# Macaron block on one core: the second FFN of blocks 0 and 1 placed between two halves of the attention, with two PSUM banks for maxima and four for scores in the second half

## Chip, cores and metric

The kernel runs on one core of one Trainium2 chip. The metric is the time of one execution on the device in microseconds (us); less is better. Three runs of the kernel before took 1068.15, 1069.31 and 1069.47 us, so the median is 1069.31 us.

## The reference, cut to what matters

```python
x = h                                            # (1, 2048, 256) float32
x = x + 0.5 * ffn(layernorm(x))                  # gate, up: 256 -> 2048, down: 2048 -> 256, weights in 4 bits
x = x + attn(layernorm(x))                       # 16 heads of 16, causal
x = x + 0.5 * ffn(layernorm(x))                  # the same weights again

def attn(h):
    q, k, v = h @ Wq.T + bq, h @ Wk.T + bk, h @ Wv.T + bv      # to heads
    scores = where(causal, einsum('bqhd,bkhd->bhqk', q, k) * 16 ** -0.5, min)
    o = einsum('bhqk,bkhd->bqhd', softmax(scores), v)          # softmax subtracts the row's maximum
    return o @ Wo.T + bo

def ffn(x):
    gate, up = x @ Wg.T, x @ Wu.T
    return (gelu_tanh(gate) * up) @ Wd.T
```

The row's maximum matters here: each score is computed twice, once with queries on the partitions to find the maxima of the rows, and once with keys on the partitions for the exponential. The maximum enters the second product as three more contraction rows.

## The kernel before, in words

The 2048 tokens are four blocks of 512 (`NB`). Everything in fp32 is split into a high and a low part (three passes, `PASSES`), so that a gate or up product of one 128-wide slice is six matmuls of 512 columns, and a down product twelve of 256.

**First FFN.** For each block b and slot q of 16, TensorE does gate and up of slice q (`gate_up`, line 653) and down of slice q-2 (`down`, line 674). ScalarE applies gelu (`gelu`, line 1083) and rounds (`high_part`), VectorE multiplies (`product`, line 1356) and subtracts (`low_part`). The projections to q, k and v of block b-1 run in slots 7 to 10 of block b; those of block 3 run inside the first steps of the attention (`LAST_UNITS`, `LAST_ROWS`, lines 272 to 275).

**Attention.** A group is (query block qt, u), u a set of four heads. `groups` (line 158) takes qt 0 and 1 for all u, then qt 2 and 3. A step (g, kb) is one key tile of 128 keys for the four heads of the group: 4(qt+1) steps for each group, 160 in all, of which steps 0 to 47 belong to qt 0 and 1. In the last four steps of a group (the diagonal) only 512, 384, 256 and 128 queries are left. A step is, in TensorE's order (lines 975 to 1003): four scores (`score`, line 740, four matmuls of 32 keys side by side), behind each of them the maxima that the plan puts there (`maxima_behind`, line 241), and then `weigh(d-1)` (line 822), the product of the last step's probabilities with the values. ScalarE does one exponential for each score (line 1207), GpSimd masks the diagonal (line 587).

**Maxima.** There are 640: one for each (group, query tile, key block, head). Each is one product of 128 queries with up to 512 keys into one PSUM bank (`maxima`, line 766) and one reduction of that bank on VectorE (line 1414; on the diagonal line 1417, with the mask). They run ahead of the scores by a plan made by hand: `quota(d)` (line 196) says how many are done by step d, `max_steps` (line 202) puts them on steps and holds each back until its keys have landed, `CUTS` (line 239) spreads a step's maxima over its four scores. 48 of them (`EARLY_SLOTS`, line 220) run in the slots of block 3 of the first FFN. When a group's maxima are complete they are split in three by GpSimd (`split_max`), turned by TensorE (`turn_max`), copied by ScalarE (`copy_max`) and sent by SP's DMA into the group's queries (`max_row`, line 459); the group's first score waits for that.

**PSUM.** Eight banks. In the attention the maxima take banks 0 to 2 in turn (`max_bank`, line 293), the scores 3 to 5 (`score_bank`, line 290), the weighted values 6, turns and gathers 7. A maximum waits until the maximum three before it has been read:

```python
if n >= N_EARLY + N_BRIDGE + MBANKS:
    pe.wait_ge(s["max_read"], n - MBANKS + 1)
```

From step `TAIL` (141) on there are no maxima left: the scores then take banks 2 to 5 and one exponential covers two banks (line 1212).

**Second FFN.** After step 159: 64 slots for blocks 0 to 3 as in the first (`gate_up2`, `down2`, lines 892 and 909). Its input needs the output projection: turning the heads of a block (`turn_heads`, line 858), projecting (`project_heads`, line 872), adding to x (`join`), normalising (`variance2`, `norm2`) and turning again (`turn2`, line 885). For blocks 0 and 1 the heads are projected in steps 142 to 151, for blocks 2 and 3 in slots 2 to 4 of the second FFN; the input of block 0 is turned in step 155.

**SP's queue** issues every DMA in program order: stores and reloads of q, k and v, the rows of maxima, loads of keys by the step that frees their slot (`keys_free`, line 171), and the output.

Of the kernel before, what the change touches and what calls it, by code (L numbers as in the profile page):

```python
# [5 lines left out]
F32 = mybir.dt.float32  # L6
# [19 lines left out]
PL = 2  # L26
# [26 lines left out]
def build_program(nc, h, Wq, bq, Wk, bk, Wv, bv, Wo, bo, gW, gS, uW, uS, dW, dS, out):  # L53
# [6 lines left out]
    with outer:  # L60
# [67 lines left out]
        def program(s, t):  # L128
# [29 lines left out]
            groups = [(qt, u) for half in range(2) for u in range(NH // NHQ) for qt in (2 * half, 2 * half + 1)]  # L158
# [3 lines left out]
            begin = [next(d for d, e in enumerate(steps) if e[0] == g) for g in range(NG_A)] + [NS]  # L162


            loads = [(n, c) for n in range(NG_A // 2) for c in range(groups[2 * n + 1][0] + 1)]

            def key_load(g, c):

                return loads.index((g // 2, c))

            def keys_free(r):

                if r < KSLOTS:
                    return 0 if r < 3 else 7
                n, c = loads[r - KSLOTS]
                return begin[2 * n + 1] + SUB * (c + 1)

            def queries_free(g):

                return (0, 0, 0, 7)[g] if g < QSLOTS else begin[g - QSLOTS + 1]  # L180

            def chunk_order(n):


                first, second = ([(g, c) for c in range(groups[g][0] + 1)] for g in (2 * n, 2 * n + 1))
                return first[:2] + second[:1] + first[2:] + second[1:] if n > NHQ else first + second

            chunks = [(g, i, c) for n in range(NG_A // 2) for g, c in chunk_order(n) for i in range(SUB)]
            EARLY = 2
            N_EARLY = NHQ * sum(1 for g, _, _ in chunks if g < EARLY)  # L190
# [3 lines left out]
            N_BRIDGE = sum(BRIDGE.values())  # L194

            def quota(d):

                if d < 14:
                    return (0, 0, 0, 0, 2, 5, 8, 12, 16, 22, 29, 36, 42, 48)[d]
                return 48 + (d - 13) * 208 // 43 if d < 56 else 256 + (d - 56) * 4  # L200

            def max_steps():

                at = [-2] * N_EARLY
                for n in range(N_EARLY, NHQ * len(chunks)):
                    g, _, c = chunks[n // NHQ]
                    d = next(d for d in range(NS) if quota(d) > n - N_EARLY)
                    ready = [keys_free(key_load(g, c)) + 2] if key_load(g, c) >= 3 else []
                    ready += [queries_free(g) + 2] if g >= 3 else []
# [6 lines left out]
            turn_at = [-2, 1] + [max_end[g] + 2 for g in range(EARLY, NG_A)]  # L216
            assert all(turn_at[g] < begin[g] for g in range(1, NG_A))


            EARLY_SLOTS = {1: 6, 2: 6, 3: 6, 4: 6, 11: 5, 12: 5, 13: 5, 14: 5, 15: 4}  # L220
            EARLY_TURNS = {4: 0}
            early, early_at = [], {}
            for q in range(NQ):
                mine = []
                for k in range(EARLY_SLOTS.get(q, 0)):
                    mine.append(len(early))
                    early.append(("max", sum(1 for u in early if u[0] == "max")))
                early_at[q] = [mine[0:2], mine[2:4], mine[4:]]
                if q in EARLY_TURNS:
                    early_at[q][2].append(len(early))  # L230
                    early.append(("turn", EARLY_TURNS[q]))
            assert sum(1 for u in early if u[0] == "max") == N_EARLY
            early_use = {u: n for n, u in enumerate(early)}
# [15 lines left out]
            def ended(d):  # L249
                return steps[d][0] if d == NS - 1 or steps[d + 1][0] != steps[d][0] else None  # L250

            def gathered(d):
# [3 lines left out]
                return ended(d - 2) if 7 < d < NS else None  # L256

            def x_numbers():

                n, turns, gathers = 0, {}, {}  # L260
                for d in range(-2, NS):
                    for g in turned(d):
                        turns[g] = n
                        n += 1
                    if gathered(d) is not None:
# [1436 lines left out]
```

## Time and profile before

| what | value |
|---|---|
| median of three runs | 1069.31 us |
| the profiled execution, first to last instruction | 1068.1 us |
| TensorE busy | 1021.9 us (96%) |
| VectorE busy | 690.3 us (65%) |
| ScalarE busy | 561.5 us (53%) |
| GpSimd busy | 95.5 us (9%) |
| TensorE's granted clock, mean | 0.995 of full speed |
| chain that ended last, share of TensorE / VectorE | 78% / 14% |

A time of a kernel is a run's own; the profile is of one execution, 1.2 us under the median. Matmuls are pipelined and their ends are modelled, so a busy TensorE is not one at its peak; idle time is read from what an engine waited for.

### The profile page before, as it was taken

How to read it: one execution, taken by the hardware profiler on the slowest of the kernel's cores; microseconds unless marked ns; L12 is line 12 of the kernel's file. 1: busy time of each engine (PE TensorE's matmuls, PEld its weight loads, DVE VectorE, ACT ScalarE, POOL GpSimd, SP SyncE). 2: the span in 40 equal slices, each digit the busy share in tenths (PEclk: the TensorE clock that was granted, in tenths of full speed). 3: DMA queues.
4: the chain of work that ended last, by engine and by line, in shares of the span. 5: the costliest groups of instructions: out<-in, count | busy, mean ns of one | idle time of the engine just before them, and what ended most of it. 6: DMA issues, size and time to landing. Idle time of an engine off the chain costs nothing.

```text
span 1068.1 us, 24258 instructions
## 1 busy us (share of the span) xinstructions
PE 1021.9 (96%) x9952; PEld 702.1 (66%) x9952; DVE 690.3 (65%) x1593; ACT 561.5 (53%) x1038; POOL 95.5 (9%) x337
## 2 busy tenths in 40 slices
PE   5999999999999788999999999999999999999998
PEld 4888888887787433333344444443468888888887
DVE  7986544445557588899989988986335344343333
ACT  6754443442443656666777777777643324243232
POOL 0000000000001135322101111011010000000000
PEclk9999999999999999999999999999999999999999
DMA  7000040043031461222012021010000000000000
GB/s 204 2 27 9 9 130 1 10 130 69 22 109 45 122 164 52 63 61 57 17 42 57 18 61 37 23 23 3 2 1 1 1 20 1 1 21 1 20 1 20
DMA packets 85184, 44.23 MB, mean 41 GB/s; under 512 B 47954, under 2 KB 85074, under 8 KB 85074
## 3 DMA queue, kind: packets, MB, share of 16 engines
q1 hardware_dynamic: 85074, 42.69, 15.2%
q8 instruction: 78, 1.28, 0.5%
q14 instruction: 32, 0.26, 0.1%
HBM read 25.63 MB, written 16.78 MB: 40 GB/s over the span
## 4 chain that ended last, share of the span: by engine, by line
PE 78%; DVE 14%; issue 2%; ACT 2%; POOL 1%; DMA 1%; SPq 0%; ACTq 0%; DVEq 0%; POOLq 0%
PE psum L903 17%; PE psum L668 15%; DVE attn_part_max L1414 9%; PE psum L762 8%; PE psum L920 8%; PE psum L683 8%; PE psum L834 7%; PE psum L789 7%; PE psum L715 2%; DVE attn_junk L1417 1%; PE psum L879 1%; PE psum L727 1%; PE psum L123 1%; ACT attn_prob L1212 1%; PE psum L846 1%
## 5 line engine op out<-in xcount | busy, mean ns | idle before, releaser
L1207 ACT ACTIVATE attn_prob<-psum 128x512 f32<-128x512 f32 (+3 forms) x564 | 264.6, 539 | 111.6 <-PE psum L762 109.4
L1414 DVE TENSOR_REDUCE attn_part_max<-psum 128x1 f32<-128x512 f32 x384 | 234.8, 684 | 5.2 <-PE psum L785 2.3
L668 PE MATMUL psum<-ffn_xt,all_w_hi 128*128 128x512 f32 x512 | 166.6, 407 | 0.0
L834 PE MATMUL psum<-attn_prob,attn_vals 128*32 128x512 f32 (+3 forms) x1280 | 145.6, 529 | 2.7 <-POOL attn_prob L587 2.4
L1417 DVE CUSTOM_DVE_ANT_0 attn_junk<-psum,attn_mask 128x128 bf16<-128x128 f32 (+3 forms) x256 | 114.5, 489 | 34.2 <-PE psum L789 25.4
L1520 DVE TENSOR_TENSOR ffn_act_out<-ffn_act_out,psum 128x512 f32<-128x512 f32 x64 | 44.1, 689 | 111.8 <-ACT ffn_act_out L1248 111.6
L1248 ACT ACTIVATE ffn_act_out<-psum 128x512 f32<-128x512 f32 x64 | 38.3, 598 | 129.9 <-PE psum L903 129.9
L668 PEld LDWEIGHTS psum<-ffn_xt,all_w_hi 128*128 128x128 f32 x512 | 91.8, 190 | 17.4 <-issue 0.3
L683 PE MATMUL psum<-all_w_hi,ffn_inner 128*128 128x256 f32 x512 | 102.4, 284 | 0.1
L668 PE MATMUL psum<-ffn_xt,all_w_lo 128*128 128x512 f32 x256 | 101.6, 397 | 0.0
L920 PE MATMUL psum<-all_w_hi,ffn_inner 128*128 128x256 f32 x512 | 100.3, 280 | 0.1
L587 POOL TENSOR_SCALAR_AFFINE_SELECT attn_prob<-attn_prob 128x128 f32<-128x128 f32 x256 | 71.1, 294 | 321.9 <-ACT attn_prob L1207 282.2
L1087 ACT ACTIVATE ffn_act_out<-psum 128x512 f32<-128x512 f32 x64 | 38.3, 598 | 99.4 <-PE psum L668 99.2
L1353 DVE TENSOR_TENSOR ffn_inner<-ffn_act_out,ffn_inner 128x512 fp32r<-128x512 f32 x64 | 44.2, 691 | 71.6 <-ACT ffn_inner L1093 71.4
L683 PEld LDWEIGHTS psum<-all_w_hi,ffn_inner 128*128 128x128 f32 x512 | 83.1, 189 | 2.6 <-issue 0.4
L920 PEld LDWEIGHTS psum<-all_w_hi,ffn_inner 128*128 128x128 f32 x512 | 82.4, 188 | 2.8 <-DVE ffn_inner L1515 0.3
L903 PE MATMUL psum<-ffn_xt_even,all_w_hi 128*128 128x512 f32 x256 | 80.6, 396 | 0.0
L903 PE MATMUL psum<-ffn_xt_odd,all_w_hi 128*128 128x512 f32 x256 | 80.5, 395 | 0.0
L1515 DVE TENSOR_TENSOR ffn_inner<-ffn_act_out,ffn_inner 128x512 fp32r<-128x512 f32 x64 | 44.3, 692 | 52.1 <-ACT ffn_inner L1254 52.1
L683 PE MATMUL psum<-all_w_lo,ffn_inner 128*128 128x256 f32 x256 | 71.8, 280 | 0.0
L920 PE MATMUL psum<-all_w_lo,ffn_inner 128*128 128x256 f32 x256 | 71.5, 279 | 0.0
L1254 ACT ACTIVATE ffn_inner<-ffn_act_out 128x512 fp32r<-128x512 f32 x64 | 40.6, 634 | 52.9 <-PE psum L920 52.2
(154 smaller groups left out, 1652.3 us busy)
## 6 DMA issues: line engine op xcount, KB each, us to landing
qk_rows<-qkv_parts SPq DMA_DIRECT2D x16, 384.0 KB, 2.5
qk_rows<-qkv_parts SPq DMA_DIRECT2D x16, 256.0 KB, 3.0
attn_q_early<-qk_rows SPq DMA_DIRECT2D x8, 384.0 KB, 3.7
attn_k_early<-qk_rows SPq DMA_DIRECT2D x8, 384.0 KB, 4.8
attn_vals<-v_rows SPq DMA_DIRECT2D x48, 64.0 KB, 4.1
attn_k<-qk_rows SPq DMA_DIRECT2D x8, 384.0 KB, 3.7
attn_q<-qk_rows SPq DMA_DIRECT2D x8, 384.0 KB, 3.5
attn_k_late<-qk_rows SPq DMA_DIRECT2D x8, 384.0 KB, 3.7
```

The source lines that it names most:

```text
L587: nc.gpsimd.affine_select(out=tile, in_=tile, compare_op=ALU.is_ge, fill=0.0, base=0, pattern=[[1, P]], channel_multiplier=-1).then_inc(s[ ...
L668: last = nc.tensor.matmul(psum[:, 2 * m + q % 2, :], w_part[a][:, 3 * g + m, pl, o:o + P], xt[:, b % 2, c, pl, :], start=(n == 0), stop=(n ...
L683: last = nc.tensor.matmul(psum[:, ACC + i // 2, (i % 2) * H:(i % 2 + 1) * H], inner[:, a, q % 2, i * P:(i + 1) * P], w_part[e][:, 3 * (c / ...
L762: last = nc.tensor.matmul(psum[r:r + 32, score_bank(n), at:BT], keys(key_load(g, c))[part, j, o * P + r:o * P + r + 32], queries(g)[part, ...
L789: last = nc.tensor.matmul(psum[k:k + 32, max_bank(n), 0:cols], queries(g)[0:KR, hd, i * P + k:i * P + k + 32], keys(r)[0:KR, hd, 0:cols], ...
L834: last = nc.tensor.matmul(psum[32 * hd:32 * hd + 32, O0, at:BT], vals[:, r % KSLOTS * SUB + kb % SUB, VALUES_AT[hd]:VALUES_AT[hd] + 32], p ...
L903: last = nc.tensor.matmul(psum[:, 2 * m + q % 2, :], w_part[a][:, 3 * g + m, pl, o:o + P], xt2[b % 2][:, c, pl, :], start=(n == 0), stop=( ...
L920: last = nc.tensor.matmul(psum[:, ACC + i // 2, (i % 2) * H:(i % 2 + 1) * H], inner2[:, a, q % 2, i * P:(i + 1) * P], w_part[e][:, 3 * (c ...
L1207: nc.scalar.activation(prob[:, n % PRING, at:BT], psum[:, score_bank(n), at:BT], ACT.Exp).then_inc(s["exp"], 1)
L1414: nc.vector.tensor_reduce(to, psum[:, bank, :], AX.X, ALU.max).then_inc(s["max_read"], 1)
L1417: nc.vector.tensor_tensor_reduce(out=junk[:, hd % 2, 0:cols], in0=psum[:, bank, 0:cols], in1=mask[:, BT - cols:BT], scale=1.0, scalar=STAR ...
L1515: nc.vector.tensor_tensor(inner2[:, 1, k % 2, :], act_out2[:, k % 2, :], as_f32(inner2[:, 0, k % 2, :]), ALU.subtract).then_inc(t["inner_l ...
```

## The change

`groups` puts the groups of qt 0 and 1 in another order (qt 0 of two sets of heads, then qt 1 of the same). The attention is cut at step 48 (`SPLIT`): the first half (qt 0 and 1) is followed by the second FFN of blocks 0 and 1, then the second half (qt 2 and 3), then the second FFN of blocks 2 and 3. The 640 maxima are placed anew: 67 in slots of blocks 2 and 3 of the first FFN (before: 48 in block 3), 125 in steps 4 to 36 (3 or 4 a step from step 5 on; before: 212 in steps 4 to 47, mostly 5 a step), 127 in slots of the second FFN of blocks 0 and 1 (4 or 5 a slot; before: none), 321 in steps 50 to 137 (3 or 4 a step; before: 380 in steps 48 to 140). Steps 37 to 47 and 138 to 159 have none.

In the first half PSUM is used as before, with paired exponentials in its steps without maxima. In the second half the scores have banks 2 to 5 from its first step on and every exponential covers two banks; the maxima have banks 0 and 1, and each waits for the one two before it. The output projection of block 0 moves to steps 39 and 42, its turn to 46; block 1's heads go into slots 1 and 2 behind the first half, block 2's into steps 148 to 156, block 3's into slots 1 and 2 behind the second half. SBUF is laid out anew (one more pair of slots for queries and for keys early, less scratch for DMA descriptors), the gather of a half's last group comes behind the first gate and up, and SP's order of loads follows.

```diff
-            groups = [(qt, u) for half in range(2) for u in range(NH // NHQ) for qt in (2 * half, 2 * half + 1)]
+            groups = [(0, 0), (0, 1), (1, 0), (1, 1), (0, 2), (0, 3), (1, 2), (1, 3)]
+            NG_H = len(groups)
+            groups += [(qt, u) for u in range(NH // NHQ) for qt in (2, 3)]
...
+            SPLIT = begin[NG_H]
+            HALVES = ((0, SPLIT), (SPLIT, NS))
...
+            EARLY_SLOTS = {(2, 0): 4, (2, 1): 4, (2, 2): 2, (2, 3): 2, (2, 4): 2, (2, 13): 6, (2, 14): 6, (2, 15): 6,
+                           (3, 0): 4, (3, 1): 4, (3, 2): 3, (3, 3): 2, (3, 4): 2,
+                           (3, 11): 4, (3, 12): 4, (3, 13): 4, (3, 14): 4, (3, 15): 4}
...
+            MID_SLOTS = {(0, 4): 5, (0, 5): 4, (0, 6): 5, (0, 7): 4, (0, 8): 5}
+            MID_SLOTS |= {(0, q): 5 for q in range(11, NQ)} | {(1, q): 4 if q == 2 else 5 for q in range(NQ)}
+            MID_TURNS = {(1, 3): NG_H}
...
-                if d < 14:
-                    return (0, 0, 0, 0, 2, 5, 8, 12, 16, 22, 29, 36, 42, 48)[d]
-                return 48 + (d - 13) * 208 // 43 if d < 56 else 256 + (d - 56) * 4
+                if d < 8:
+                    return (0, 0, 0, 0, 2, 5, 8, 12)[d]
+                return 12 + (d - 7) * (N_HALF - N_EARLY - 12) // 29
+
+            def late_quota(d):
+                whole, first = NHQ * len(chunks) - LATE, 2 * 32 - (N_MID - 112)
+                return (d - 49) * first // 16 if d < 66 else first + (d - 65) * (whole - first) // 72
...
-            WEIGHT_STEP, TURN_STEP = 141, 155
-            HEADS_STEP, SUM_STEP = {142: 0, 148: 1}, {146: 0, 151: 1}
-            HEADS_SLOT = {0: 2, 3: 3}
+            WEIGHT_STEP = 38
+            HEADS_STEP, SUM_STEP, TURN_STEP = {39: 0, 148: 2}, {42: 0, 151: 2}, {46: 0, 156: 2}
+            HEADS_SLOT = 1
...
-            TAIL = max(max_at) + 1
+            TAILS = (max(a for a in max_at if a < SPLIT) + 1, SPLIT)
...
             def score_bank(n):
-                return S0 + n % SBANKS if n < 4 * TAIL else 2 + (n - 4 * TAIL) % TAIL_BANKS
+                h = half_of(n // 4)
+                if n < 4 * TAILS[h]:
+                    return S0 + (n - 4 * HALVES[h][0]) % SBANKS
+                return 2 + (n - 4 * TAILS[h]) % TAIL_BANKS
...
             def max_bank(n):
                 if n < N_EARLY:
-                    return 4 + early_use["max", n] % 2
-                return (2, X0)[n % 2] if n < N_EARLY + N_BRIDGE else M0 + n % MBANKS
+                    return 4 + early_place["max", n] % 2
+                if n < N_EARLY + N_BRIDGE:
+                    return (2, X0)[(n - N_EARLY) % 2]
+                if N_HALF <= n < LATE:
+                    return 4 + mid_place["max", n] % 2
+                return M0 + (n % 2 if n >= LATE else n % MBANKS)
...
-                            if n >= N_EARLY + N_BRIDGE + MBANKS:
+                            bridge = N_EARLY + N_BRIDGE
+                            if bridge + MBANKS <= n < N_HALF:
                                 pe.wait_ge(s["max_read"], n - MBANKS + 1)
+                            elif n >= LATE + 2:
+                                pe.wait_ge(s["max_read"], n - 1)
...
+                        def slot_step(work, u):
+
+                            kind, n = work[u]
+                            if u >= 2:
+                                kind_2, n_2 = work[u - 2]
+                                if kind_2 == "max":
+                                    pe.wait_ge(s["max_read"], n_2 + 1)
+                                else:
+                                    pe.wait_ge(s["x_free"], turn_use[n_2] + 1)
+                            if kind == "max":
+                                maxima(n)
+                            else:
+                                turn_max(n)
...
+                        def second_ffn(first):
+                            for b in (first, first + 1):
+                                pe.wait_ge(t["xt_lo"], b + 1)
+                                for q in range(NQ):
+                                    work = mid_at[b, q] if first == 0 else ((), (), ())
+                                    for u in work[0]:
+                                        mid_step(u)
+                                    gate_up2(b, q, 0)
+                                    for u in work[1]:
+                                        mid_step(u)
+                                    gate_up2(b, q, 1)
+                                    if b == first and q == 0:
+                                        gather(NG_H * (first // 2 + 1) - 1)
...
+                                    for u in work[2]:
+                                        mid_step(u)
+                                    if q >= 2:
+                                        down2(b, q - 2)
...
+                        for half, (first, end) in enumerate(HALVES):
+                            attend(first, end)
+                            second_ffn(2 * half)
```

## Rows read from the trace of the kernel before

**Rows 1.** The page: busy time of each engine; VectorE's reads of full maxima.

```profile
PE 1021.9 (96%) x9952; PEld 702.1 (66%) x9952; DVE 690.3 (65%) x1593; ACT 561.5 (53%) x1038; POOL 95.5 (9%) x337
...
L1414 DVE TENSOR_REDUCE attn_part_max<-psum 128x1 f32<-128x512 f32 x384 | 234.8, 684 | 5.2 <-PE psum L785 2.3
```

**Rows 2.** Busy time by stage: window, its length, engines, clock, DMA share, GB/s.

```profile
377.00:496.00 119.00, 107.99 (x1814) 45.63 (x1810) 109.28 (x325) 73.63 (x174) 46.02 (x144) 1.00 0.30 71
496.00:737.00 241.00, 236.77 (x3808) 99.35 (x3799) 219.77 (x521) 183.92 (x386) 33.09 (x127) 1.00 0.15 35
737.00:785.00 48.00, 43.59 (x535) 20.40 (x528) 17.36 (x40) 32.97 (x42) 7.60 (x29) 1.00 0.01 2
785.00:1068.00 283.00, 279.61 (x1624) 244.31 (x1623) 112.06 (x190) 92.49 (x143) 0.00 (x0) 1.00 0.03 8
```

**Rows 3.** Timeline of ScalarE: gelus of slots 13 to 15 of block 3; of the second FFN.

```profile
328.24 0.60 ACT L1087 ACTIVATE ffn_act_out<-psum 128x512 f32<-128x512 f32 x1 [2.51 <-PE psum L668]
...
333.19 0.60 ACT L1087 ACTIVATE ffn_act_out<-psum 128x512 f32<-128x512 f32 x1 [2.73 <-PE psum L668]
...
338.45 0.60 ACT L1087 ACTIVATE ffn_act_out<-psum 128x512 f32<-128x512 f32 x1 [2.99 <-PE psum L668]
...
869.21 0.60 ACT L1248 ACTIVATE ffn_act_out<-psum 128x512 f32<-128x512 f32 x1 [2.10 <-PE psum L903]
...
873.41 0.60 ACT L1248 ACTIVATE ffn_act_out<-psum 128x512 f32<-128x512 f32 x1 [2.10 <-PE psum L903]
```

**Rows 4.** Timeline of VectorE: a run of reads of maxima back to back.

```profile
502.31 11.81 DVE L1414 TENSOR_REDUCE attn_part_max<-psum 128x1 f32<-128x512 f32 x19
```

**Rows 5.** Timeline of ScalarE: exponentials (start, us): step 48, steady steps, steps without maxima.

```profile
495.75 1.57 ACT L1207 ACTIVATE attn_prob<-psum 128x512 f32<-128x512 f32 x3 [0.97 <-PE psum L762]
...
578.57 2.06 ACT L1207 ACTIVATE attn_prob<-psum 128x512 f32<-128x512 f32 x4 [0.54 <-PE psum L762]
581.18 2.07 ACT L1207 ACTIVATE attn_prob<-psum 128x512 f32<-128x512 f32 x4 [0.54 <-PE psum L762]
...
752.57 3.77 ACT L1212 ACTIVATE attn_prob<-psum 128x1024 f32<-128x1024 f32 x4 [3.04 <-PE psum L762]
```

**Rows 6.** Timeline of TensorE and VectorE in two steady steps of four maxima.

```profile
540.18 0.39 PE L789 MATMUL psum<-attn_k_early,attn_q 96*32 96x512 bf16 x4
...
541.37 0.10 PEld L789 LDWEIGHTS psum<-attn_k_early,attn_q 96*32 96x32 bf16 x4 [0.15 <-DVE attn_part_max L1414]
541.49 0.39 PE L789 MATMUL psum<-attn_k_early,attn_q 96*32 96x512 bf16 x4
541.71 1.03 PE L834 MATMUL psum<-attn_prob,attn_vals 128*32 128x512 f32 x8
...
542.57 0.39 PE L762 MATMUL psum<-attn_q_early,attn_k 99*32 99x512 bf16 x4
...
542.78 0.39 PE L789 MATMUL psum<-attn_k_early,attn_q 96*32 96x512 bf16 x4
...
543.29 3.23 DVE L1414 TENSOR_REDUCE attn_part_max<-psum 128x1 f32<-128x512 f32 x5 [0.19 <-PE psum L789]
```

**Rows 7.** Timeline of TensorE: its longest wait for a maximum's bank in block 3.

```profile
262.10 0.81 PE L785 MATMUL psum<-attn_k_early,attn_q_early 96*128 96x384 bf16 x2 [2.13 <-DVE attn_part_max L1417]
```

**Rows 8.** Timeline of TensorE: output projection, end of the attention, first gate product.

```profile
748.75 3.14 PE L879 MATMUL psum<-proj_wt_o,proj_ot_even 128*128 128x256 f32 x24
...
774.36 1.23 PE L123 MATMUL psum<-all_ident,ffn_xb 128*128 128x128 f32 x8
...
781.09 0.71 PE L762 MATMUL psum<-attn_q,attn_k_late 99*32 99x128 bf16 x16
...
784.74 0.47 PE L903 MATMUL psum<-ffn_xt_even,all_w_hi 128*128 128x512 f32 x1
```

**Rows 9.** Timeline of TensorE: a group's first score behind its row of maxima.

```profile
402.37 0.40 PE L762 MATMUL psum<-attn_q,attn_k 99*32 99x512 bf16 x4 [1.07 <-DMA attn_q<-attn_max_rows]
```

**Rows 10.** Busy time by window, as rows 2: where the granted clock fell.

```profile
370.00:380.00 10.00, 7.68 (x96) 3.21 (x96) 7.21 (x24) 6.31 (x12) 1.18 (x4) 0.83 0.85 243
```

More of the change, by code:

```diff
@@ L178, in queries_free, with loads_before @@
+            def loads_before(r):
+                return [e for e in range(r) if key_slot(e) == key_slot(r)]
+            def keys_free(r):
+                before = loads_before(r)
+                if not before:
+                    return 0 if r < 4 else 7
+                half, u, c = loads[before[-1]]
+                return begin[groups.index((2 * half + 1, u))] + SUB * (c + 1)
             def queries_free(g):
-                return (0, 0, 0, 7)[g] if g < QSLOTS else begin[g - QSLOTS + 1]
+                return 0 if g < QSLOTS else begin[g - QSLOTS + 1]
@@ L182, in chunk_order @@
             def chunk_order(n):
                 first, second = ([(g, c) for c in range(groups[g][0] + 1)] for g in (2 * n, 2 * n + 1))
[L186 to L190, printed above, removed]
+                return first[:2] + second[:2] + first[2:] + second[2:] if n > NHQ else first + second
@@ new lines, in program, with slot_work @@
+            EARLY_TURNS = {(3, 0): 0, (3, 1): 1}
+            N_EARLY = sum(EARLY_SLOTS.values())
+            EARLY = 3
+            MID_SLOTS = {(0, 4): 5, (0, 5): 4, (0, 6): 5, (0, 7): 4, (0, 8): 5}
+            MID_SLOTS |= {(0, q): 5 for q in range(11, NQ)} | {(1, q): 4 if q == 2 else 5 for q in range(NQ)}
+            MID_TURNS = {(1, 3): NG_H}
+            N_MID = sum(MID_SLOTS.values())
+            def slot_work(slots, turns, first):
+                work, at = [], {}
+                for b in range(NB):
+                    for q in range(NQ):
+                        mine = []
+                        for _ in range(slots.get((b, q), 0)):
+                            mine.append(len(work))
+                            work.append(("max", first))
+                            first += 1
+                        at[b, q] = [mine[0:2], mine[2:4], mine[4:]]
+                        if (b, q) in turns:
+                            at[b, q][2].append(len(work))
+                            work.append(("turn", turns[b, q]))
+                return work, at
@@ L215, in program @@
             max_end = [max_at[NHQ * ends[g] + NHQ - 1] for g in range(NG_A)]
-            turn_at = [-2, 1] + [max_end[g] + 2 for g in range(EARLY, NG_A)]
-            assert all(turn_at[g] < begin[g] for g in range(1, NG_A))
[L220 to L233, printed above, removed]
+            turn_at = [{-2: 1, -1: SPLIT + 1}.get(max_end[g], max_end[g] + 2) for g in range(NG_A)]
+            for g in EARLY_TURNS.values():
+                turn_at[g] = -2
+            for g in MID_TURNS.values():
+                turn_at[g] = -1
+            assert all(turn_at[g] < begin[g] for g in range(1, NG_A))
             def turned(d):
@@ L743, in score @@
                             n = 4 * d + j
+                            h = half_of(d)
                             if kb == 0 and j == 0:
@@ L1664, in build_program @@
+                        for half, (first, end) in enumerate(HALVES):
+                            attend(first, end)
+                            second_ffn(2 * half)
         NORM = "aggr var std rstd xb "
```

652 lines of the change are left out of this document (356 added, 296 removed).

## Prediction

> **What bounds the kernel now.** I read the page first. TensorE is busy 1021.9 of 1068.1 us and no other engine comes near [rows 1], so the time is TensorE's work plus its waits. The busy time by stage says where those lie [rows 2]. In the second FFN they are nil: with gelus 4.20 us apart [rows 3] nothing can be gained there. In steps 8 to 47 (stage 377:496) VectorE is busy 109.28 of 119 us; these steps carry 200 of the 640 maxima, mostly five each, and VectorE sets their pace. In steps 48 to 140 (stage 496:737) TensorE is busy 236.77 of 241 us.
>
> The timelines give prices of a step of full width. Five full maxima cost VectorE five reads at 11.81 / 19 = 0.62 us [rows 4], 3.1 us; with four the step is 581.18 - 578.57 = 2.61 us [rows 5]. The four-maxima step is TensorE's: eight products 0.22 us apart, and 0.86 us for the weighing (541.71 to 542.57) [rows 6]. Without maxima two such steps are four paired exponentials, 3.77 us [rows 5], so about 1.85 us a step, now ScalarE's pace.
>
> The profiled execution is 1.2 us under the median of the runs; the sum is made against its 1068.1 us, and 1.2 is added at the end.
>
> **The change part by part.**
>
> *Maxima in the middle FFN.* 127 maxima go into slots that have no slack on TensorE. Their price is in block 3 of the first FFN: the last two slots with maxima take 4.95 and 5.26 us (328.24, 333.19, 338.45) against 4.20 [rows 3]. That is 1.81 us for ten maxima with 2816 columns; at 2.4 GHz the columns are 1.17 us, so each maximum also costs 0.063 us. The 127 have 95 x 512 + 32 x 320 = 58,880 columns: 24.5 + 8.0 = 32.5 us. Bounds: 24.5 if the extra is hidden; 40 if VectorE's other work (additions, statistics, norms in slots 2, 5 and 7) stops TensorE as it did in block 3, by 2.13 us [rows 7]. In a plain slot it doesn't: five reads and two products need about 4.5 us of a slot of 5.5. I take 33.
>
> *Early maxima.* 19 more, with 6656 columns: 2.8 + 1.2 us, and one more turn of maxima, 0.2. They stand thinner at slots 2 to 4, where the 2.13 us wait was [rows 7], so I take back 1.7: +2.5 (bounds -1 and +5).
>
> *First half.* Steps 8 to 47 now take 118.5 us, to 495.75 [rows 2, 5]. Steps 8 to 36 will have 113 maxima, four a step, which is under VectorE's pace. Priced like stage 496:737, 241 / 93 = 2.59 us a step [rows 2], 29 steps are 75; more of them are narrow and more maxima are on the diagonal, so I take 70.5. Steps 37 to 47 have none. Stage 737:785 had 19 such steps in 48 us [rows 2] with two projections of heads (3.1 us each), three turns (1.2 each) and the turn of the weights (half as long) [rows 8], 10.5 in all: 2.0 us a bare step. Eleven are 22, with one projection, two turns and the weights 28. The turn for block 0 comes in step 46, and the split behind it (two passes of VectorE over two banks) has only two narrow steps to hide under: +2. Steps 0 to 7 hold narrower scores: -1.5. Together 70.5 + 30 against 118.5, and -1.5: -19.5. Bounds -26 and -13.
>
> *Second half, work.* Now 495.75 to 784.74, 289.0 us [rows 5, 8]. 59 maxima leave: eight were fifth ones (3.1 - 2.6 = 0.5 each), the others 0.22: -15. One projection of heads, one turn and the weights' turn leave: -5. The last gather now stands behind a gate product: -0.6. Paired exponentials buy nothing while TensorE sets the pace: ScalarE sits idle 0.54 us in each four-maxima step [rows 5].
>
> *Second half, the banks.* Here the change adds a wait. With three banks, the fourth maximum of a step already waits for the first one's bank: issued 540.18, weights released at 541.37 by VectorE, next issue 541.49, a round trip of 1.31 us that just fits [rows 6]. With two banks the third waits for the first, the fourth for the second. Walk one step from its first maximum's issue: a read starts 0.51 later (542.78 to 543.29) [rows 6]; reads follow at 0.62 and last 0.68 [rows 1]. The third maximum issues at 1.31; the second's read ends at 0.51 + 0.62 + 0.68 = 1.81, the fourth issues 0.12 later (541.37 to 541.49) at 1.93; then 0.22, the weighing 0.86, the next score 0.22: 3.23 us instead of 2.61. TensorE takes its work in order, so weighing and scores queue behind the waiting maximum, and VectorE idles while TensorE weighs. With three maxima: 1.31 + 0.22 + 0.86 + 0.44 = 2.83 instead of 2.61 - 0.22 = 2.39. By the plan, steps 50 to 137 hold 24 steps of full width with four full maxima (0.62 each), 20 with three (0.44), 26 with diagonal ones (the same walk with reads of 0.2 to 0.6 us gives 0.2 to 0.7; 0.45), and 18 narrow ones (0.25): 14.9 + 8.8 + 11.7 + 4.5 = 40. Bounds 25 (if the plan's uneven steps let a bank free itself in the weighing) and 49. No step of before shows two banks, so this is the least certain term. Take 39. The second half: -15 - 5 - 0.6 + 39 = +18.
>
> *One more passage each way.* From the last full score work to the first gate product the end took 784.74 - 781.09 - 0.7 = 3 us [rows 8]; the attention's second start costs 0.5. +3.5 (bounds 1 and 6).
>
> *Queues at nothing.* SP's queue now has block 0's output ahead of group 8's row of maxima: that output is added in slot 2 of block 1, the row is copied in slot 3, and its first score is twelve slots away. GpSimd's masks and splits keep their order. If a load came late, its maxima would wait in TensorE's order, as the row below.
>
> *Rows of maxima.* Groups 6, 7 and 14 get their turn two steps or one ahead of their first score; one such group waited 1.07 us [rows 9]: +1.
>
> Sum: 33 + 2.5 - 19.5 + 18 + 3.5 + 1 = +38.5. 1068.1 + 38.5 + 1.2 = 1107.8; I say 1107.
>
> **A rule weighed.** ScalarE's four single exponentials take 2.07 us, two pairs about 1.85, so pairing saves 0.22 us a step. In stage 496:737 ScalarE is busy 183.92 of 241 us [rows 2]: not the bound. The Trainium skill (Perfetto Trace Analysis, Optimizing Scalar/DVE Operations) says that grouping operations into larger ones raises throughput where the engine is saturated. By that rule, taken alone, the second half would gain; the trace says that its condition isn't met.
>
> **Rivals.**
> *A. Two banks suffice.* The reads hide between the products and the 39 us don't come: 1068. For it: VectorE's reads, 4 x 0.62 = 2.48, fit in 2.61 if never starved. Against: the measured round trip of 1.31 us. It decides once the added wait in a four-maxima step is under 0.1 us.
> *B. ScalarE sets the second half's pace and pairing frees it.* Then the wait of A doesn't decide, and 0.22 us x 96 steps come off besides: 1068 - 21 = 1047, faster. It decides if exponentials end the wait ahead of most scores. Some weight loads do wait for them, but the matmuls behind these follow at 0.22 us without a gap [rows 6]. Little chance.
> *C. The clock falls.* It fell to half for a short stretch in 370:380 (mean 0.83), costing 1.7 us [rows 10], yet stayed at 1.00 through 377:496, where TensorE waited 11 of 119 us [rows 2]. If the new regular waits bring one such fall in each 10 us of the second half, that is 30 x 1.7 = 51 us: 1158. The Trainium skill (TensorE: Matmul & The Clock Gate, A second HAM failure mode: psum-queue depth-cycling) describes such oscillation when TensorE idles briefly while cycling through banks. Here the trace speaks against it.
> *D. The middle FFN breaks up.* Maxima in order with VectorE's products delay inner products: 0.5 us in each of 26 slots, +13: 1120.
>
> **How the numbers follow.** Forecast 0.75 (own range 1090 to 1122, from the bounds above, which won't all fall one way); A 0.10, spread around 1068 (0.05 faster, 0.02 same, 0.03 slower); B 0.03; C 0.04; D 0.08. 0.2% (2.1 us) is about what a measurement of this kernel tells from no change. Faster 0.08, same 0.02, slower 0.90. The range 1082 to 1123 leaves out most of A, B and C and the forecast's tails.
>
> **What would show it.** Right: steps of four full maxima 3.2 us apart in the second half, TensorE's weight loads for maxima waiting for VectorE twice a step, VectorE idle beside them; middle slots of 5.4 to 5.5 us; steps 8 to 47 about 101 us. Wrong: steps of 2.6 us there (A), ScalarE without gaps (B), a clock row under 1.00 (C), middle slots over 6 us (D).

## The result, and the profile after

The changed kernel took 1096.07 us (median of four runs, 1093.83 to 1097.95) against 1069.39 us in the runs beside it: a ratio of 1.0247 (95% interval 1.0230 to 1.0263), slower by 27 us. Forecast were 1107, in a range of 1082 to 1123. The profiled execution has a span of 1094.2 us; the one of before had 1068.1.

The page shows where the idle time stands: one of VectorE's reads of full maxima lasts as long as before (685 and 684 ns), but VectorE now sits 59.7 us idle ahead of them instead of 5.2 [rows 1], waiting for TensorE's products of maxima (line 887).

```profile
PE 1032.2 (94%) x9514; PEld 694.8 (63%) x9514; DVE 700.5 (64%) x1605; ACT 546.5 (50%) x828; POOL 96.0 (9%) x337
...
L1557 DVE TENSOR_REDUCE attn_part_max<-psum 128x1 f32<-128x512 f32 x384 | 243.9, 685 | 59.7 <-PE psum L887 42.6
```

The cuts between the stages are in two timelines: ScalarE's exponentials (lines 1343 and 1348) and TensorE's first gate products (line 1020).

```profile
375.92 2.31 ACT L1343 ACTIVATE attn_prob<-psum 128x512 f32<-128x512 f32 x4 [1.49 <-PE psum L857]
...
647.94 2.91 ACT L1348 ACTIVATE attn_prob<-psum 128x1024 f32<-128x1024 f32 x3
```

```profile
479.15 0.74 PE L1020 MATMUL psum<-ffn_xt_even,all_w_hi 128*128 128x512 f32 x2 [0.17 <-DVE ffn_xt_even L1654]
...
645.92 1.05 PE L857 MATMUL psum<-attn_q_early,attn_k_early 99*32 99x512 bf16 x16
...
950.62 0.73 PE L1020 MATMUL psum<-ffn_xt_even,all_w_hi 128*128 128x512 f32 x2
```

The table takes its stretches from these starts and from [rows 5, 8]. After the change, the first part of the second FFN (the middle FFN) lasts from the gate product at 479.15 to the first exponential of step 48, the second part from the gate product at 950.62 to the end.

| stretch | before | after | change |
|---|---|---|---|
| to the first exponential of step 8 | 377.3 | 375.9 | -1.4 |
| step 8 to step 48 (after: to the first gate product) | 118.5 | 103.2 | -15.3 |
| both parts of the second FFN | 283.4 | 168.8 + 143.6 | +29.0 |
| second half of the attention | 289.0 | 302.7 | +13.7 |

The sum is +26.0; the two spans differ by 26.1. The windows of middle FFN and second half say what kind of time it is (columns as in [rows 2]): in the first TensorE is busy 167.69 of 169 us, in the second it waits 21 of 253 us, where stage 496:737 of before waited 4 of 241 [rows 2]. The granted clock was 1.00 and 0.99 in them. The hundredth is one fall at the start of the second half, to 0.50 (the 1.2 GHz level) in the third window below; TensorE had just stood still for 2.06 us (646.97 to 649.02), behind ScalarE's table load in the row under it.

```profile
479.00:648.00 169.00, 167.69 (x957) 132.32 (x957) 125.92 (x251) 47.36 (x74) 1.65 (x8) 1.00 0.04 12
648.00:901.00 253.00, 231.60 (x3456) 85.18 (x3460) 190.59 (x439) 168.50 (x192) 29.75 (x116) 0.99 0.12 30
650.10:653.50 3.40, 3.40 (x28) 1.08 (x24) 0.00 (x0) 1.93 (x3) 0.00 (x0) 0.50 0.02 4
```

```profile
646.65 1.28 ACT L1348 ACT_TABLE_LOAD   x1 [3.11 <-PE psum L857]
```

One step of four full maxima in the second half (rows of the timeline of TensorE and VectorE; line 857 are scores, 887 maxima, 948 the weighing):

```profile
741.35 0.39 PE L887 MATMUL psum<-attn_k_late,attn_q_early 96*32 96x512 bf16 x4
...
741.79 0.39 PE L887 MATMUL psum<-attn_k_late,attn_q_early 96*32 96x512 bf16 x4
...
741.80 2.49 DVE L1557 TENSOR_REDUCE attn_part_max<-psum 128x1 f32<-128x512 f32 x4 [0.60 <-PE psum L887]
...
742.54 0.10 PEld L887 LDWEIGHTS psum<-attn_k_late,attn_q_early 96*32 96x32 bf16 x4 [0.64 <-DVE attn_part_max L1557]
...
743.14 0.10 PEld L887 LDWEIGHTS psum<-attn_k_late,attn_q_early 96*32 96x32 bf16 x4 [0.48 <-DVE attn_part_max L1557]
743.14 0.40 PE L887 MATMUL psum<-attn_k_late,attn_q_early 96*32 96x512 bf16 x4
...
743.37 1.03 PE L948 MATMUL psum<-attn_prob,attn_vals 128*32 128x512 f32 x8
...
744.45 0.39 PE L887 MATMUL psum<-attn_k_early,attn_q_early 96*32 96x512 bf16 x4
```

In these rows the third maximum goes out 1.19 us after the first (742.54 - 741.35), the fourth 0.60 us behind it, each when VectorE gives the bank back; then comes the weighing, in which VectorE has nothing to read and idles 0.60 us. From first maximum to first maximum it is 3.10 us (3.09 in most such steps).

### The profile page after: what moved, and what is told of

It reads as the page before. It is cut to its first block, busy times and chain, and to the rows that moved or that the text cites. A ratio compares the mean times of both kernels' runs of the same rounds, so it can differ in the third digit from the quotient of the medians.

```text
span 1094.2 us, 23298 instructions
## 1 busy us (share of the span) xinstructions
PE 1032.2 (94%) x9514; PEld 694.8 (63%) x9514; DVE 700.5 (64%) x1605; ACT 546.5 (50%) x828; POOL 96.0 (9%) x337
## 4 chain that ended last, share of the span: by engine, by line
PE 78%; DVE 10%; issue 3%; ACT 3%; DMA 2%; POOL 1%; SPq 1%; ACTq 0%; DVEq 0%; POOLq 0%
PE psum L1020 16%; PE psum L763 14%; PE psum L948 9%; PE psum L1039 8%; PE psum L778 8%; PE psum L887 7%; PE psum L857 6%; DVE attn_part_max L1557 5%; PE psum L883 3%; ACT attn_prob L1348 2%; PE psum L810 2%; PE psum L123 1%; PE psum L995 1%; PE psum L822 1%; DMA qk_rows<-qkv_parts 1%
## 5 line engine op out<-in xcount | busy, mean ns | idle before, releaser
L1557 DVE TENSOR_REDUCE attn_part_max<-psum 128x1 f32<-128x512 f32 x384 | 243.9, 685 | 59.7 <-PE psum L887 42.6
L1348 ACT ACTIVATE attn_prob<-psum 128x1024 f32<-128x1024 f32 (+2 forms) x246 | 219.2, 919 | 106.0 <-PE psum L857 103.9
L1560 DVE CUSTOM_DVE_ANT_0 attn_junk<-psum,attn_mask 128x128 bf16<-128x128 f32 (+3 forms) x256 | 117.2, 489 | 49.4 <-PE psum L887 32.1
L1039 PE MATMUL psum<-all_w_hi,ffn_inner 128*128 128x256 f32 x512 | 103.8, 287 | 0.2
L778 PE MATMUL psum<-all_w_hi,ffn_inner 128*128 128x256 f32 x512 | 101.5, 282 | 0.3 <-DVE all_x L1508 0.2
L677 POOL TENSOR_SCALAR_AFFINE_SELECT attn_prob<-attn_prob 128x128 f32<-128x128 f32 x256 | 70.5, 297 | 265.2 <-ACT attn_prob L1348 196.7
L1496 DVE TENSOR_TENSOR ffn_inner<-ffn_act_out,ffn_inner 128x512 fp32r<-128x512 f32 x64 | 44.1, 689 | 65.9 <-ACT ffn_inner L1227 65.6
L1020 PE MATMUL psum<-ffn_xt_odd,all_w_hi 128*128 128x512 f32 x256 | 86.0, 417 | 0.0
L1020 PE MATMUL psum<-ffn_xt_even,all_w_hi 128*128 128x512 f32 x256 | 84.3, 411 | 0.2 <-DVE ffn_xt_even L1654 0.2
L1343 ACT ACTIVATE attn_prob<-psum 128x512 f32<-128x512 f32 (+3 forms) x148 | 64.2, 501 | 31.8 <-PE psum L857 30.9
```

What stands on the lines that cost most here:

```text
L677: nc.gpsimd.affine_select(out=tile, in_=tile, compare_op=ALU.is_ge, fill=0.0, base=0, pattern=[[1, P]], channel_multiplier=-1).then_inc(s[ ...
L778: last = nc.tensor.matmul(psum[:, ACC + i // 2, (i % 2) * H:(i % 2 + 1) * H], inner[:, a, q % 2, i * P:(i + 1) * P], w_part[e][:, 3 * (c / ...
L1020: last = nc.tensor.matmul(psum[:, 2 * m + q % 2, :], w_part[a][:, 3 * g + m, pl, o:o + P], xt2[b % 2][:, c, pl, :], start=(n == 0), stop=( ...
L1039: last = nc.tensor.matmul(psum[:, ACC + i // 2, (i % 2) * H:(i % 2 + 1) * H], inner2[:, a, q % 2, i * P:(i + 1) * P], w_part[e][:, 3 * (c ...
L1343: nc.scalar.activation(prob[:, n % PRING, at:BT], psum[:, score_bank(n), at:BT], ACT.Exp).then_inc(s["exp"], 1)
L1348: nc.scalar.activation(prob[:, n % PRING:n % PRING + 2, at:BT], psum[:, bank:bank + 2, at:BT], ACT.Exp).then_inc(s["exp"], 2)
```

## The experiments

### Three banks for maxima again, and three for scores

```diff
-            TAILS = (max(a for a in max_at if a < SPLIT) + 1, SPLIT)
+            TAILS = (max(a for a in max_at if a < SPLIT) + 1, max(max_at) + 1)
...
-                return M0 + (n % 2 if n >= LATE else n % MBANKS)
+                return M0 + n % MBANKS
...
-                            elif n >= LATE + 2:
-                                pe.wait_ge(s["max_read"], n - 1)
+                            elif n >= LATE + MBANKS:
+                                pe.wait_ge(s["max_read"], n - MBANKS + 1)
```

> The changed kernel with one thing undone: in the second half of the attention the maxima have three banks (0 to 2) and the scores three (3 to 5) with single exponentials, as before the change; the split of the attention and the middle FFN stay. Theory (two banks for maxima make TensorE wait for VectorE's reads twice a step): the step of four full maxima goes from 3.09 back to 2.61 us, the second half from 304 to about 268 us, the whole to about 1060 us (1055 to 1066), under both kernels. Rival A (two banks suffice, the loss is elsewhere): no change, 1096. Rival B (pairing frees ScalarE): slower than 1096.

Measured: 1063.71 us, ratio to before 0.9948 (0.9930 to 0.9966). With the split of the banks undone, the change is a gain of 6 us instead of a loss. This run gives back the third bank and takes away the paired exponentials; e4 below tells the two apart. The timeline of its exponentials has the step back at 730.12 - 727.50 = 2.62 us:

```profile
727.50 2.06 ACT L1343 ACTIVATE attn_prob<-psum 128x512 f32<-128x512 f32 x4 [0.23 <-PE psum L857]
730.12 1.09 ACT L1343 ACTIVATE attn_prob<-psum 128x512 f32<-128x512 f32 x2 [0.55 <-PE psum L857]
```

### Two banks alone, in the kernel before

```diff
             def max_bank(n):
+                if n >= TWO_FROM:
+                    return M0 + n % 2
...
+                            if n in (TWO_FROM, TWO_FROM + 1):
+                                pe.wait_ge(s["max_read"], n)
+                            elif n > TWO_FROM:
+                                pe.wait_ge(s["max_read"], n - 1)
```

> The kernel before with the two banks alone: from step 48 on its maxima use banks 0 and 1 in turn and each waits for the one two before it; scores, exponentials, order and plan stay. Theory: the steps 48 to 140 get longer by up to 0.48 us each (3.09 against 2.61 us), 93 steps, some narrow: +30 to +44, about 1107 us. If two banks cost only beside the changed kernel's other edits: 1069.

Measured: 1107.25 us, ratio 1.0353 (1.0337 to 1.0368): +37.7 us. Its timeline of TensorE repeats the step of the changed kernel, third maximum 1.19 us after the first (559.67 - 558.48), next step 3.09 us after this one:

```profile
558.48 0.39 PE L797 MATMUL psum<-attn_k_early,attn_q 96*32 96x512 bf16 x4
...
559.67 0.40 PE L797 MATMUL psum<-attn_k_early,attn_q 96*32 96x512 bf16 x4
...
561.57 0.39 PE L797 MATMUL psum<-attn_k_early,attn_q 96*32 96x512 bf16 x4
```

### What pairing is worth

The edit is the first and not the others of e1, with its wait for the last reads: two banks for maxima, three for scores.

> The changed kernel with two banks for maxima, but three banks for scores and single exponentials in the second half's steps with maxima, so that bank 2 stands idle: the worth of the paired exponential alone. Theory: ScalarE is not the bound at 3.09 us a step, so 1094 to 1099 us. Rival B (pairing buys ScalarE's time): +0.2 us in each of 88 steps, 1114 us.

Measured: 1094.44 us (1092.89 to 1095.03), 1.6 us under the changed kernel, which is within the spread of its runs. Pairing buys nothing at this pace; what it would be worth beside three banks for maxima was not run, as it needs a ninth bank. Against e1 only the banks of the maxima differ: 1094.44 - 1063.71 = 30.7 us is their price. Step by step in the two traces (steps 50 to 137, 30.0 us): 24 steps of four full maxima cost 0.44 us each, 20 of three 0.23, 26 with maxima on the diagonal 0.25, 18 narrow ones 0.46.

### The weighing moved as a whole: a theory that fell

```diff
                                 for j in range(4):
+                                    if first and j == 2 and d > first:
+                                        weigh(d - 1)
                                     score(d, j)
...
-                                if d > first:
+                                if d > first and not first:
                                     weigh(d - 1)
```

> The changed kernel with the same two banks, but in the second half the weighing of the last step stands between the second and the third score instead of behind the fourth. Theory: VectorE now reads the first two maxima while TensorE weighs, so only one wait of a step is left bare; by the same walk as in the prediction, with the measured 3.09 us as its start, a step takes about 2.8 us, -0.2 to -0.25 in each of some 88 steps: about 1077 us (1072 to 1085). Rival (TensorE only waits later, for exponentials): within 3 us of 1096.

Measured: 1135.22 us, ratio 1.0611 (1.0595 to 1.0627), 39 us slower than the changed kernel; neither theory had that. The step of four maxima stayed at 3.09 us. The walk behind the expectation had counted one step and not the next: moved as a whole, the weighing still parts one run of four maxima from another; the step is only turned round. And it now stands close behind the exponentials that it needs. The waits show that cost (engine, line, what for: us in total, times, longest); in the changed kernel the same row is 4.7 us:

```profile
PEld psum L948 <- ACT attn_prob L1350: 54.5, 62, 1.9
```

Steps of three maxima took 2.90 us instead of 2.71, and in the steps without maxima (138 to 159) 62.9 us instead of 46.8. There the granted clock fell as well, to a mean of 0.91. It was 0.50 in 940:945, and in 930:935 before that TensorE had been busy 2.00 of 5 us:

```profile
922.00:980.00 58.00, 44.06 (x505) 17.84 (x498) 11.21 (x37) 35.90 (x41) 5.59 (x22) 0.91 0.01 1
```

How much of those 16 us is the clock and how much the waits was not told apart.

### The weighing in halves: by heads, then by queries

```diff
+                                    if first and j == 1 and d > first:
+                                        weigh(d - 1, range(0, 2))
...
-                                    weigh(d - 1)
+                                    weigh(d - 1, range(2, 4) if first else range(NHQ))
```

> The changed kernel with the same two banks, but in the second half each weighing is cut in two: heads 0 and 1 behind the second score's maximum, heads 2 and 3 at the end of the step as now. Moving the weighing as a whole only turned the step round: the four maxima still followed each other with one score between. Cut in two it puts 0.43 us of work between the second and the third maximum. Theory (round trip of a bank 1.19 us, reads 0.62 us apart): the third maximum then finds its bank free and the fourth waits 0.1 us: a step of four takes about 2.75 us instead of 3.09, one of three 2.5 instead of 2.7; 20 to 25 us less, about 1073 us. Rival (the wait is not made by what stands between the maxima): 1093 to 1099.

Measured: 1120.52 us, ratio 1.0467 (1.0452 to 1.0482): a miss, with steps of four at 3.08 us. TensorE's timeline shows what a half is. It has two heads and two passes; the first pass begins at 743.94, the second at 744.38:

```profile
743.94 0.60 PE L948 MATMUL psum<-attn_prob,attn_vals 128*32 128x512 f32 x2
744.04 0.38 PE L857 MATMUL psum<-attn_q_more,attn_k_more 99*32 99x512 bf16 x2
...
744.38 0.59 PE L948 MATMUL psum<-attn_prob,attn_vals 128*32 128x512 f32 x2
...
745.00 0.10 PEld L887 LDWEIGHTS psum<-attn_k_late,attn_q_early 96*32 96x32 bf16 x4 [0.52 <-DVE attn_part_max L1560]
```

Two heads take 0.44 us a pass, and four heads take 0.43 (the whole weighing 0.86 [rows 6]): products of 32 columns of weights lie side by side, so leaving two out saves nothing. The next score starts beside them (744.04), and so the half doesn't part the maxima: TensorE still waits for VectorE's read at 745.00. How these pieces add up to 3.08 was not worked out. Of the 24 us over the changed kernel, 10 lie in steps 138 to 159 (56.8 instead of 46.8 us, with a granted clock of 0.91 over 58 us), as in e3.

The cut by queries is this, on the kernel of e4:

> The kernel with two banks and single exponentials (e4, 1094.4 us), with each weighing of full width in the second half's steps with maxima cut in two by queries: queries 0 to 255 of all four heads behind the second score's maximum, queries 256 to 511 at the end of the step. Cut by heads (e6) a half took as long as the whole, since the four heads' products lie side by side in TensorE; cut by queries a half should take 0.43 us. Theory (as for e6, now with 0.43 us between the second and the third maximum): a step of four full maxima takes about 2.75 us instead of 3.09, one of three 2.5; about 1077 us (1070 to 1084). Rival (the weighing's first half waits for the last step's fourth exponential, as in e3, and that gives the gain back): 1090 to 1100.

```diff
+                                    if j == 1 and halved(d - 1, first):
+                                        weigh(d - 1, 0, BT // 2)
...
-                                    weigh(d - 1)
+                                    weigh(d - 1, BT // 2 if halved(d - 1, first) else 0)
```

Measured: 1074.23 us, ratio 1.0048 (1.0033 to 1.0063), 20.2 us under its base e4. Its output lacks the first key tile's share for queries 0 to 255 of each group of the second half (inferred from the edit and from e12, where nothing is missing): the start flag of the product for queries 256 to 511 took it away. The version with the whole sum:

> As e10, but the first key tile of a group is weighed whole (its products carry the flag that starts the sum in the bank; in e10 the second half's start took the first half's products with it, so that they were missing in the output). Theory: 8 of the 62 cut steps are whole again, at most 0.3 us each: 1075 to 1078 us, with all of the sum in the output.

Measured: 1074.24 us, ratio 1.0046 (1.0030 to 1.0062). Steps of four took 2.67 us and of three 2.39, still with two banks. TensorE's timeline shows the halves of 0.43 us between the maxima, and the next score right behind each:

```profile
736.98 0.39 PE L887 MATMUL psum<-attn_k_early,attn_q_early 96*32 96x512 bf16 x4
737.20 0.61 PE L948 MATMUL psum<-attn_prob,attn_vals 128*32 128x256 f32 x8
737.63 0.39 PE L857 MATMUL psum<-attn_q_more,attn_k_early 99*32 99x512 bf16 x4
```

So the price of two banks is not the banks as such but that only one score stands between second and third maximum; two thirds of the 30.7 us (20.2) come back by work put there.

### What the round trip is made of

```diff
-                                nc.vector.tensor_reduce(to, psum[:, bank, :], AX.X, ALU.max).then_inc(s["max_read"], 1)
+                                nc.vector.tensor_reduce(to, psum[:, bank, 0:32 if n >= LATE else BT], AX.X, ALU.max
+                                                        ).then_inc(s["max_read"], 1)
```

> The changed kernel, in which VectorE reads 32 columns instead of 512 of each maximum off the diagonal in the second half; the values are wrong, as most keys are left out, the products are whole. Theory (the price of two banks is the round trip: 0.45 us to the start of the read, 0.6 us of read, 0.12 us back): the read falls to 0.1 us, the round trip to about 0.7 us, under the 0.88 us in which TensorE comes to the third maximum by itself; the step of four goes to 2.61 us, the whole to about 1076 us (1070 to 1080). If the hand-over and not the read makes the price: over 1088.

Measured: 1069.61 us, ratio 1.0005 (0.9995 to 1.0015), 26.5 us less; steps of four full maxima 2.61 us. VectorE leaves most keys out of these maxima. More came off than the 20 us expected, since the 18 narrow steps gained 0.51 us each as well. The read fell to 0.19 us, the round trip to 0.77 (738.47 to 739.24):

```profile
738.47 0.47 PE L887 MATMUL psum<-attn_k_early,attn_q_early 96*32 96x512 bf16 x4
...
738.99 0.19 DVE L1557 TENSOR_REDUCE attn_part_max<-psum 128x1 f32<-128x32 f32 x1 [1.05 <-PE psum L887]
...
739.24 0.47 PE L887 MATMUL psum<-attn_k_early,attn_q_early 96*32 96x512 bf16 x4
```

### The price of a maximum in the middle FFN

e5 cuts product and read of the 127 middle maxima to 32 columns and so leaves most keys out, e8 does it in the read alone.

```diff
+                            if N_HALF <= n < LATE:
+                                cols = 32
...
-                                nc.vector.tensor_reduce(to, psum[:, bank, :], AX.X, ALU.max).then_inc(s["max_read"], 1)
+                                nc.vector.tensor_reduce(to, psum[:, bank, 0:32 if N_HALF <= n < LATE else BT], AX.X,
+                                                        ALU.max).then_inc(s["max_read"], 1)
```

> The changed kernel with the 127 maxima of the middle FFN cut to 32 columns, in the product and in VectorE's reading of it; their values are wrong, as most keys are left out of them. Theory (a maximum costs its columns in a slot that TensorE fills; 0.222 us measured for five of full width in a slot of 5.31 us, of which 0.19 to 0.21 us are columns): slots of five go from 5.31 to about 4.3 us, the whole by -24 to -26 us, about 1071 us. By the 0.063 us fixed cost of the prediction: slots of 4.5 us, -21 us, 1075. If VectorE's order sets the pace of these slots (rival D): they stay above 4.8 us, over 1083.

> The changed kernel with the middle maxima's products whole, but VectorE reads 32 columns of each; their values are wrong, as most keys are left out. Theory (VectorE's reads lie beside TensorE's work in the middle slots): 1093 to 1097 us. Rival D (the reads hold the slots up): 1080 or less.

Measured: e5 1079.02 us (ratio 1.0095, 1.0073 to 1.0117), 17 us less and not 24; e8 1094.54 us (1.0227, 1.0213 to 1.0241), nearly the changed kernel. VectorE's reads hide. A slot of five takes 517.34 - 512.03 = 5.31 us between the gelus of the changed kernel:

```profile
512.03 0.60 ACT L1384 ACTIVATE ffn_act_out<-psum 128x512 f32<-128x512 f32 x1 [2.47 <-PE psum L1020]
...
517.34 0.60 ACT L1384 ACTIVATE ffn_act_out<-psum 128x512 f32<-128x512 f32 x1 [1.37 <-PE psum L1020]
```

and 4.62 in e5, not 4.3. The timeline of TensorE in e5 shows where the rest is: two narrow maxima (line 885) take 0.06 us, but the two gate products right behind them take 0.54 us (511.87 to 512.41), where two others take 0.46 (512.65 to 513.11).

```profile
511.81 0.22 PE L885 MATMUL psum<-attn_k_more,attn_q_early 96*128 96x32 bf16 x2
511.87 0.70 PE L1022 MATMUL psum<-ffn_xt_even,all_w_hi 128*128 128x512 f32 x2
512.41 0.40 PE L1022 MATMUL psum<-ffn_xt_even,all_w_lo 128*128 128x512 f32 x1
512.65 0.62 PE L1022 MATMUL psum<-ffn_xt_even,all_w_hi 128*128 128x512 f32 x2
513.11 0.39 PE L1022 MATMUL psum<-ffn_xt_even,all_w_lo 128*128 128x512 f32 x1
```

### Less in the middle, and another order of banks in the tail

> The kernel with three banks in the second half (e1) and 15 maxima moved from the last three middle slots (0.222 us each) into steps 50 to 65, which then carry four instead of three: 0.15 us each by steps of 2.61 and 2.46 us. Theory (a maximum's price is much the same wherever TensorE sets the pace): -1 to 0 us against e1, about 1063 us. If its place mattered much (middle slots dear): -3 us or more.

Measured: 1064.03 us, ratio 0.9942 (0.9929 to 0.9954); e1 had 0.9948. In its trace the middle became 3.4 us shorter and steps 48 to 66 3.6 us longer: 0.23 us for each of 15 maxima in either place; the 0.15 us of the expectation, from two kinds of steady steps, was too low.

```diff
-                return 2 + (n - 4 * TAILS[h]) % TAIL_BANKS
+                return 2 + (n - 4 * TAILS[h] + 2) % TAIL_BANKS
...
-                            if n == 4 * TAILS[h]:
+                            if n == 4 * TAILS[h] + 2:
```

> The kernel with three banks in the second half (e1), and in the stretches without maxima (steps 37 to 47 and 138 to 159) the first pair of scores takes banks 4 and 5 and the second pair 2 and 3, so that the score that waits for the last maxima to be read is the third and not the first. Theory: in e1 the first score of step 138 waits 0.57 us for them while ScalarE has nothing to do, and the stretch behind it goes at ScalarE's pace, so 0.5 to 1 us of each passage comes off: -1 to -2 us against e1, about 1062 us. Rival (the pairs' own exponentials take it back): 1063.5 or more.

Measured: 1063.98 us, ratio 0.9956 (0.9940 to 0.9972). No gain: in the profiled executions its second half was 0.7 us shorter than e1's and steps 0 to 47 1.8 us longer, which the edit doesn't explain. The fastest version that computes the reference is e1 (e9 and e13 are no different from it): 6 us under before.

## Why the prediction came out as it did

**The banks, +39.** The step that decided the sign was right in kind: 3.23 and 2.83 us were forecast for steps of four and three maxima, 3.09 and 2.71 came. The term was too large, 30.7 us measured by e4 against e1 (with single exponentials on both sides). Three things were mis-sized. The round trip is 1.19 us and not 1.31, the read starting 0.45 us behind the product (741.80) and not 0.51: in [rows 6] the weights were released 1.19 us after the issue too (540.18 to 541.37), and the 0.12 us from there to the product, counted as part of the way back, were the score ahead of it; after the change load and product begin together (743.14). With the measured issues at 1.19 and 1.79 the same walk gives 1.79 + 0.22 + 0.86 + 0.22 = 3.09 us. Without the wait three maxima take 2.46 us (e1), not the 2.39 that was subtracted. And of the 26 diagonal steps each cost 0.25, not 0.45; the narrow ones cost more than thought, 0.46 against 0.25.

**Maxima in the middle FFN, +33.** Slot by slot against the late blocks it was +26.3, or 0.207 us a maximum. The 58,880 columns at 2.4 GHz were 24.5, the lower bound; the fixed 0.063 us was the error. It was worked out from the last two slots of block 3 [rows 3], where ten maxima cost 0.64 us more than their columns; in a middle slot five full ones cost 5.31 - 4.20 = 1.11 us, 0.04 more than theirs. What makes the two early slots dearer wasn't tried. Rival D fell (e8, and slots of 5.31 us).

**One more passage, +3.5.** From last full score work to gate product it was 2.65 us (476.50 to 479.15, forecast 3), but the second start took 2.0 us (645.92 to 647.94) instead of 0.5: ScalarE loads its table for exponentials there, 1.28 us (646.65). The sum of both FFN parts, +29.0, holds it.

**First half, -19.5, and early maxima, +2.5.** Steps 8 to 47 with the passage were forecast at -18 + 3 = -15 and came at -15.3. That this fits is luck: steps 8 to 36 took about 75 us and not 70.5 (the first exponential of step 37 starts at 451.07), and from there to the gate product it was 28 us and not 28 + 2 + 3 = 33, so two misses of nearly 5 us cancel. Up to step 8 the forecast was 2.5 - 1.5 = +1.0, measured -1.4, in two parts: the thinner early slots gave back more of the stall in block 3 [rows 7] than the 1.7 us counted (between two gelus around it 9.62 us became 5.79), and steps 0 to 7 less than 1.5 (33.9 to 33.3 us).

**Second half.** Forecast +18 and +1 for the rows of maxima, measured +13.7; the banks' term was 8.3 us too large, and 3 us were lost elsewhere. About 1.7 us (an estimate: half the clock over 3.4 us) are the fall of the clock at 650.10. The other 1.3 are step 66, where TensorE waits for a load of keys and values, in e1 too:

```profile
693.27 1.91 SPq L535 DMA_DIRECT2D attn_vals<-v_rows  x1
...
697.48 0.24 PE L887 MATMUL psum<-attn_k_early,attn_q_more 96*32 96x128 bf16 x4 [1.64 <-issue]
```

The profile names no releaser, but the last of that load's three transfers, issued at 693.27, landed at 697.38, 0.10 us ahead of the product; in e1 it landed at 691.54 and the product began at 691.63. So "queues at nothing" was wrong by this wait. That clock and load make up the 3 us supposes that the -15, -5 and -0.6 of the prediction held; they were not measured apart. Ahead of step 132 the first score of a group waits for its row of maxima, the +1 of the prediction:

```profile
884.44 0.10 PEld L857 LDWEIGHTS psum<-attn_q_more,attn_k_early 99*32 99x32 bf16 x4 [1.42 <-DMA attn_q_more<-attn_max_rows]
```

**The rule weighed, and rivals A, B, C.** ScalarE was not the bound: singles are no slower than pairs (e4), so B fell. The Trainium skill's sentence on grouping (Perfetto Trace Analysis, Optimizing Scalar/DVE Operations) holds only where the engine is saturated. Here ScalarE was busy 168.50 of 253 us in the second half, and pairing gained nothing, which agrees. A fell with e1 and e2. C's regular falls didn't come: the clock was 0.99 over the second half, with one fall of 3.4 us, after the stop at the table load and before the first of the regular waits, and 1.00 in 654:901, where these waits are. Longer falls came in e3 and e6, to 0.91 over 58 us, both in steps without maxima.

The terms that were too large lay on one side: 8.3 us in the banks, 6.7 in the middle FFN, 2.4 up to step 8. Against them stand the 3 us of load and clock in the second half and some 2 around the passages. That is the way from +38.5 to +26.0.

## What to carry to other kernels

Before giving a buffer away, walk a whole period in the engine's own order, round into the next: issue, start of the read, the read, hand-back, and what the issuing engine has to do meanwhile. Here a ring of two came near a ring of three (steps of 2.67 against 2.61 us) only when such work lay between the second and the third use; the block of work moved as a whole merely turned the period round, and it helped when cut in two along its moving columns. And a grouping that frees an engine which already idles cannot pay for a bank that the critical path was using.

## What was not expected of the hardware

Two products of 32 weight columns took as long as four (0.44 and 0.43 us a pass, e6), so a half of such work must be cut along the moving side. A product of 32 moving columns of a maximum cost (4.62 - 4.20) / 5 = 0.084 us in a filled slot, one of 512 columns 0.222: a sixteenth of the columns for over a third of the price. A start flag on one half of a bank's columns took away what had been summed in the other half (e10 against e12). By the Trainium skill (PSUM — Partial Sum Buffer, The four PSUM rules) a product with that flag clears the written marks of the whole bank in its partitions, whichever columns it writes; e10, whose sums lacked that share, agrees. And TensorE's granted clock fell to 0.91 over 58 us in two kernels that move the weighing also in the steps without maxima (e3, e6). Two waits for VectorE in every step of 3.09 us left it at 1.00.
